# A routed feed-forward kernel: the pass that places the tokens is dissolved into the stages on either side of it

**Trace summary.** How to read it: one execution, slowest core, us unless ns; L and a number is a source line. 1 busy time by engine, 2 the same in 40 slices (tenths; PEclk the granted TensorE clock), 3 DMA queues, 4 the chain that set the end, 5 groups by cost and what they waited for, 6 DMA issues and landing times. The chain is left out here.

```text
span 4878.0 us, 100485 instructions
## 1 busy us (share of the span) xinstructions
PE 4442.2 (91%) x27994; PEld 3573.9 (73%) x27997; DVE 2716.9 (56%) x8171; ACT 2084.5 (43%) x4288; POOL 2548.3 (52%) x2445
## 2 busy tenths in 40 slices
PE   7959997999996999999999999997959799999998
PEld 6848886888885666666666666666848688888777
DVE  5654442333334777877777777775654333333355
ACT  2325532333332555555555555562325333333322
POOL 7925403455553445544554555547926545644355
PEclk9979998999997999999999999998979899999999
DMA  7737623333333445545554545434527533333277
GB/s 253 239 119 229 202 89 109 118 120 129 125 122 94 143 148 151 151 138 153 145 154 135 156 146 150 147 108 156 173 78 254 179 118 118 131 126 122 72 239 226
DMA packets 531008, 727.69 MB, mean 149 GB/s; under 512 B 43600, under 2 KB 390224, under 8 KB 530768
## 3 DMA queue, kind: packets, MB, share of 16 engines
q1 hardware_dynamic: 478544, 557.25, 37.4%
q0 software_dynamic: 52224, 167.82, 10.3%
HBM read 430.77 MB, written 292.03 MB: 148 GB/s over the span
## 5 line engine op out<-in xcount | busy, mean ns | idle before, releaser
L1998 DVE CUSTOM_DVE_ANT_0 at_masked<-at_psS,at_beyond 128x256 f32<-128x256 f32 (+1 forms) x2048 | 909.2, 485 | 312.2 <-PE at_psS L2119 282.3
L1879 ACT ACTIVATE at_probT<-at_psT 128x384 f32<-128x384 f32 x1024 | 454.4, 491 | 259.1 <-PE at_psT L2137 257.0
L1876 ACT ACTIVATE at_probT<-at_psT 128x512 f32<-128x512 f32 x512 | 305.8, 598 | 448.8 <-PE at_psT L2134 448.8
L2119 PE MATMUL at_psS<-at_k_st,at_q_st 96*128 96x256 f32 (+1 forms) x2048 | 484.2, 319 | 7.1 <-DMA at_q_st<-stack_d 5.3
L1806 POOL TENSOR_SCALAR_AFFINE_SELECT at_probT<-at_probT 128x512 f32<-128x512 f32 x384 | 245.3, 639 | 465.0 <-ACT at_probT L1879 367.9
L2119 PEld LDWEIGHTS at_psS<-at_k_st,at_q_st 96*128 96x128 f32 x2048 | 390.3, 195 | 46.0 <-DVE at_nmax L1998 12.8
L2137 PE MATMUL at_psT<-at_q_st,at_k_st 98*128 98x384 f32 x1024 | 388.9, 381 | 8.0 <-ACT at_probT L1879 4.8
L2149 PE MATMUL at_psC<-at_probT,at_v_col 128*32 128x256 f32 (+1 forms) x4096 | 386.7, 449 | 5.5 <-POOL at_probT L1810 1.7
L1810 POOL TENSOR_SCALAR_AFFINE_SELECT at_probT<-at_probT 128x512 f32<-128x512 f32 x384 | 243.6, 634 | 237.4 <-ACT at_probT L1876 237.4
L2137 PEld LDWEIGHTS at_psT<-at_q_st,at_k_st 98*128 98x128 f32 x1024 | 203.2, 199 | 81.3 <-ACT at_probT L1879 67.0
L2134 PE MATMUL at_psT<-at_q_st,at_k_st 98*128 98x512 f32 x512 | 244.7, 479 | 12.7 <-DMA at_q_st<-at_mT_lo 11.6
(11 more groups left out here) (429 smaller groups left out, 14031.1 us busy)
## 6 DMA issues: line engine op xcount, KB each, us to landing
stack_d<-at_pr_hi SPq DMA_DIRECT2D x128, 512.0 KB, 2.8
at_k_st<-stack_d SPq DMA_DIRECT2D x128, 384.0 KB, 4.3
at_q_st<-stack_d SPq DMA_DIRECT2D x256, 192.0 KB, 4.8
stack_d<-at_pr_lo SPq DMA_DIRECT2D x128, 256.0 KB, 3.1
grouped_d<-zeros SPq DMA_DIRECT2D x20, 1024.0 KB, 7.7
f2e_x<-grouped_d SPq DMA_DIRECT2D x148, 128.0 KB, 2.1
routed_d<-f2e_o SPq DMA_DIRECT2D x148, 128.0 KB, 1.7
f1e_x<-grouped_d SPq DMA_DIRECT2D x144, 128.0 KB, 2.1
```

What stands on the lines that cost most here:

```text
L1876: act.activation(probT[t][:, 2 * i:2 * i + 2, 0:2 * P], bank[:].rearrange("p (h q) -> p h q", h=2), ACT.Exp).then_inc(ex_ok, 1)
L1879: act.activation(probT[t][:, i, :], bank[:, 0:3 * P], ACT.Exp).then_inc(ex_ok, 1)
L1998: last = dve.tensor_tensor_reduce(masked[(S_AT[t] + i) % S_BANKS][:, n * 2 * P:n * 2 * P + w].rearrange("p (a c) -> p a c", c=P), psS[(S_A ...
L2119: last = pe.matmul(psS[(S_AT[t] + i) % S_BANKS][:, n * 2 * P:n * 2 * P + w], q_st[g][0:ROWS, head, t * P:(t + 1) * P], k_st[g][0:ROWS, hea ...
```

**Timings so far.**

| what | us |
|---|---|
| median of three runs | 4886.31 |
| profiled execution, its time / span | 4879.54 / 4878.0 |
| PE / DVE / ACT / POOL busy in the span | 4442.2 / 2716.9 / 2084.5 / 2548.3 |
| first stage of f1: PE, DVE, POOL busy between 30 and 130 | 85.40, 55.29, 79.67 of 100 |
| first stage of f2: PE, DVE, POOL busy between 3420 and 3520 | 93.37, 67.94, 96.90 of 100 |
| around the second stage of f1: PE busy between 275 and 350 | 12.02 + 6.08 + 0 + 0 + 2.87 = 20.97 of 75 |
| around the second stage of f2: PE busy between 3575 and 3650 | 7.03 + 5.27 + 0 + 0.90 + 7.53 = 20.73 of 75 |

**Reference program.**

```python
x = x + 0.5 * ffn(layernorm(x))          # f1
x = x + window_attention(layernorm(x))
x = x + 0.5 * ffn(layernorm(x))          # f2, same weights

def ffn(x):                              # 16384 tokens of 256, 32 experts, inner width 512
    shared_out = swiglu(x, shared weights)
    logits = x @ gate_w
    topk_ids, topk_val = argmax(logits), max(logits)
    xs = x * sigmoid(topk_val)
    order = argsort(topk_ids)            # tokens of one expert side by side
    routed = grouped swiglu(xs[order], weights of the expert)
    return shared_out + routed[inverse of order]
```

**Modification.** The second stage is gone. In the first stage POOL adds each tile's one-hot row to a running sum per partition (`add_up`), PE makes the ranks from that sum and from the one-hot rows with two bf16 matmuls per chunk (`count`, in the spare part of an output bank), and DVE picks the rank of each token (`rank`). The third stage takes the totals with one matmul, computes the first row of each expert (`first_places`), and places 16 tiles at a time (`places`, ahead of the first slice and in the next seven); the tables follow in chunks 2 and 3, and the sigmoid runs on ACT at its start. The scaling of the normalisation moves from POOL to DVE; POOL keeps the root. The zero fill of f1 is spread three parts to a group (two before, with four up front), and its 4 MB tail is issued after the groups. The loops of the third stage have six chunks written out ahead, four before.

```diff
 (first stage, SP)
                 def body(i):
                     for m in range(KI):
-                        at = at_slot(i, m + 2)
+                        at = at_slot(i, m + 1)
                         if at:
                             pass_on(*at)
...
-                pass_on(ZERO, 1)
+                each_group(sp, body)
                 if fill:
-                    for n in range(PER_GROUP * lead, s.PARTS):
-                        clear(n)
                     _, tail, zeros, filled = fill
                     tail = tail.rearrange("(p r) d -> p r d", p=P)
                     sp.dma_start(tail, zeros[:].unsqueeze(1).broadcast_to([P, tail.shape[1], D])).then_inc(filled, 16)
-                each_group(sp, body)
                 store(END)
 (first stage, POOL)
-                    for j in range(J):
-                        last = pool.tensor_scalar(xn[n][:, j, :], x[un][:, j, :], mv[n][:, j, 0:1], rstd[n][:, j:j + 1],
-                                                  ALU.subtract, ALU.mult)
-                    last.then_inc(xn_ok, 1)
+                def add_up(i, k):
+
+                    pool.wait_ge(oh_ok, seq(i, k) + 1)
                     for j in range(J):
+                        at = J * seq(i, k) + j
+                        pool.wait_ge(sums_ok, at + 1)
+                        pool.tensor_tensor(sums[:, ds(at + 1, 1), :], sums[:, ds(at, 1), :],
+                                           onehot[:, ds(chunk_of(i, k) * J + j, 1), :], ALU.add).then_inc(sums_ok, 1)
 (first stage, DVE)
+                def scale(i, k):
+                    n, u, un = seq(i, k), side(i, k), side(i, k, RING)
+                    dve.wait_ge(rstd_ok, n + 1)
+                    if positive(uses(i, k)):
+                        dve.wait_ge(xn_out[u], 16 * uses(i, k))
+                        dve.wait_ge(t_ok, n - 1)
+                    for j in range(J):
+                        last = dve.tensor_scalar(xn[u][:, j, :], x[un][:, j, :], mv[u][:, j, 0:1], rstd[u][:, j:j + 1],
+                                                 ALU.subtract, ALU.mult)
+                    last.then_inc(xn_ok, 1)
+
+                def rank(i, k, bank):
+                    n, c = seq(i, k), chunk_of(i, k)
+                    dve.wait_ge(rank_ps, n + 1)
+                    dve.tensor_tensor(hit[bank][:], psO[bank][:, J * E:2 * J * E].rearrange("p (j e) -> p j e", j=J),
+                                      onehot[:, ds(c * J, J), :], ALU.mult).then_inc(hit_ok, 1)
+                    dve.wait_ge(hit_ok, n + 1)
+                    dve.tensor_reduce(ranks[:, ds(c * J, J)], hit[bank][:], AX.X, ALU.add).then_inc(ranked, 1)
 (first stage, PE)
+                def count(i, k, bank, beside):
+
+                    n = seq(i, k)
+                    if not beside:
+                        bank_free(bank)
+                        former[bank] = []
+                    pe.wait_ge(sums_ok, J * n + J)
+                    out = psO[bank][:, J * E:2 * J * E].rearrange("p (j e) -> p j e", j=J)
+                    pe.matmul(out, ones_bf[:], sums[:, ds(J * n, J), :], start=True, stop=False)
+                    pe.matmul(out, upper_bf[:], onehot[:, ds(chunk_of(i, k) * J, J), :], start=False,
+                              stop=True).then_inc(rank_ps, 1)
+                    former[bank] = former[bank] + [(hit_ok, n + 1)]
 (third stage, POOL, DVE and PE)
                 def send(t):
                     pool.wait_ge(scaled_ok, t + 1)
+                    pool.wait_ge(place_ok, t // PART + 1)
...
+                def first_places():
+
+                    dve.wait_ge(made, 3)
+                    dve.wait_ge(total_ps, 1)
+                    step(dve.tensor_scalar(n_i[:], total, float(P - 1), None, ALU.add))
+                    step(dve.tensor_scalar(t_i[:], n_i[:], 7, None, ALU.arith_shift_right))
+                    step(dve.tensor_copy(t_e[:], t_i[:]))
+                    step(dve.tensor_tensor_scan(cum[:], t_e[:], zero[:].broadcast_to([P, E]), 0.0, ALU.add, ALU.add))
...
+                def places(n):
+
+                    ts, u = slice(n * PART, (n + 1) * PART), n % 2
+                    step(dve.tensor_tensor(starts[u][:], tokens.onehot[:, ts, :], start_of[:].unsqueeze(1).broadcast_to([P, PART, E]),
+                                           ALU.mult))
+                    step(dve.tensor_reduce(start[u][:], starts[u][:], AX.X, ALU.add))
+                    dve.tensor_tensor(place[:, ts], tokens.ranks[:, ts], start[u][:], ALU.add).then_inc(place_ok, 1)
...
+                if scatter:
+                    first_places()
+                    places(0)
                 lo_of(0, 0)
...
+                if scatter:
+                    pe.matmul(total, ones_bf[:], tokens.sums[:, NTL, :], start=True, stop=True).then_inc(total_ps, 1)
                 turn(0, 0, 0)
```

More of the change, by code:

```diff
@@ L8 @@
 from contextlib import ExitStack
+from dataclasses import dataclass
 import concourse.bass as bass
@@ L48, in __init__ @@
         self.HD = self.D // self.H
+@dataclass
+class Tokens:
+    onehot: object
+    top_logit: object
+    ranks: object
+    sums: object
+    tile_run: object
+    run_expert: object
+    run_end: object
+    more_quads: object
 def ds(start, size):
@@ L83, in semaphores, with lead_ffn @@
     return taken
-def lead_ffn(nc, s, tag, x_d, xn_d, y_d, per, lead, gate_w, shared_w, sw_hi, sw_lo, onehot, top_logit, ident, fill):
+def lead_ffn(nc, s, tag, x_d, xn_d, y_d, per, lead, gate_w, shared_w, sw_hi, sw_lo, tokens, ident, ones_bf, upper_bf, fill):
     with ExitStack() as ctx:
@@ L105, in lead_ffn @@
         J, KD, D, KI, I, CH, E = s.J, s.KD, s.D, s.KI, s.I, s.CH, s.E
-        assert per * lead == s.NCH and per in (2, 4) and lead % 2 == 0 and lead >= 8
+        onehot, top_logit, ranks, sums = tokens.onehot, tokens.top_logit, tokens.ranks, tokens.sums
+        assert per * lead == s.NCH and per == KI and lead % 2 == 0 and lead >= 8
         RING = 4
         LAST = lead - 1
-        PER_GROUP = s.PARTS // lead
+        PER_GROUP = (s.PARTS + lead - 1) // lead
+        assert PER_GROUP * (lead - 4) <= s.PARTS
         DOWN_AT = {1: (0, 1), 2: (2, 3)}
@@ L197, in lead_ffn @@
         idx = [sb(f"idx{u}", [P, J]) for u in range(2)]
+        hit = [sb(f"hit{u}", [P, J, E]) for u in range(2)]
         psT = [ps(f"psT{k}", [P, CH]) for k in range(KD)]
@@ L227, in lead_ffn @@
         oh_ok = sem("oh_ok")
+        sums_ok = sem("sums_ok")
+        rank_ps = sem("rank_ps")
+        hit_ok = sem("hit_ok")
+        ranked = sem("ranked")
         g_ps = sem("g_ps")
@@ L371, in _ @@
                 pool.wait_ge(consts, 2)
-                scale(START, 1)
-                scale(ZERO, 0)
+                root(START, 1)
+                root(ZERO, 0)
                 halves(START, 0, 0)
-                scale(ZERO, 1)
+                root(ZERO, 1)
+                add_up(START, 1)
                 each_group(pool, body)
+                add_up(END, 2)
+                add_up(END, 3)
                 add(END)
@@ L471, in body @@
                         dve.tensor_tensor(h[m % 2][:], act_g[m % 2][:], psU[m % 2][:], ALU.mult).then_inc(h_ok, 1)
+                        at = at_slot(i, m - 4)
+                        if at:
+                            rank(*at, m % 2)
                         at = at_slot(i, m - 2)
                         if at:
-                            route(*at)
+                            route(*at, m % 2)
                         dve.wait_ge(hhi_ok, KI * c + m + 1)
@@ L487, in _ @@
                 norm(ZERO, 1)
-                route(START, 1)
+                route(START, 1, 0)
                 each_group(dve, body)
[L490 to L494, removed]
+                rank(END, 0, 0)
+                route(END, 2, 0)
+                route(END, 3, 1)
+                rank(END, 2, 1)
+                rank(END, 3, 0)
+                dve.wait_ge(ranked, s.NCH)
             @block.tensor
@@ L500, in bank_free @@
                 def bank_free(bank):
-                    if bank in former:
-                        pe.wait_ge(*former[bank])
+                    for read in former.get(bank, ()):
+                        pe.wait_ge(*read)
                 def turn(i, k):
@@ L544, in body @@
                         back = group(i, -1)
[L545 to L548, removed]
+                        before = at_slot(back, -1)
+                        former[0] = [(lg_ok, seq(back, 2) + 1), (hit_ok, seq(back, 0) + 1)]
+                        former[1] = [(lg_ok, seq(back, 1) + 1)] + ([(hit_ok, seq(*before) + 1)] if before else [])
                     pe.wait_ge(lo_ok, c + 1)
@@ L743, in shared_ffn @@
-def shared_ffn(nc, s, tag, x_d, xn_d, y_d, first, count, sw_hi, sw_lo, place, ident, scatter=None, gather=None):
+                count(END, 2, 1, False)
+                count(END, 3, 0, False)
+def shared_ffn(nc, s, tag, x_d, xn_d, y_d, first, count, sw_hi, sw_lo, tokens, place, ident, ones_bf, scatter=None, gather=None):
```

(125 more changed lines are left out.)

202 lines of the change are left out of this document (34 added, 168 removed).

**Estimate beforehand.** The prediction took the kernel as bound by TensorE almost everywhere and, where the change acts, by a hole in its work; 80 + 6 - 4 = 82 us saved gave 4804 us, range 4774 to 4836.

**Outcome.** The kernel now needs 1.3% less time.

The changed kernel takes 4823.22 us (median of four runs, 4817.3 to 4834.61) against 4886.63 us before in the same comparison: a ratio of 0.9872, interval 0.9852 to 0.9893, or 63 us less.

What follows compares the result with a forecast made beforehand.

Steps and rivals of the forecast that it cites:

- 80 us from the two pauses: Between first and third stage: third stage's matmuls start near 309 instead of 350 us, 40 us saved in each feed-forward.
- The third stage's own start: After the stage boundary: loading, transposing and splitting the third stage's first chunk stays, about 12 us.
- the first places, set at 2 us on the path: Start of the third stage: computing the first places ahead of the first split adds 2 us.
- The first stage wins 3 us in each feed-forward: First stage: the limit passes from POOL to DVE, so only 3 us are won per feed-forward, two rank matmuls per chunk included.
- One scaling took 427 ns and not 524: First stage: DVE takes on 128 scalings at up to 524 ns, 67 us over some 255 us.
- not 95 to 100: First stage: DVE, at 67.64 of 100 us before, ends at 95 to 100 per cent with scalings and ranks.
- The ranks had been counted as DVE's busy time of 18 us in all: First stage: the ranks add about 18 us of work to DVE.
- 4 us for the late 4 MB tail of the zero fill: In f1: the late tail stands ahead of the last store in its queue and takes back about 4 us.

**Why the prediction was right in its outcome, and where its steps missed.**

The main cause, stated outright: the change takes a chain on VectorE of some 45 us out of TensorE's way in each feed-forward. In the profile TensorE's pause between the first stage and the shared stage behind it fell from 62.7 to 15.2 us in the first feed-forward and from 62.6 to 14.7 in the second. With 43.6 us of VectorE work of no use put back at that point in both, the pauses went to 55.1 and 54.6 us and the kernel from 4823.2 to 4909.4 us, 26 us slower than the kernel before: the pauses account for 80 of these 86 us.

The forecast was 4804 us within 4774 to 4836, and 4823.2 us were measured. Step by step:

- *80 us from the two pauses.* The mechanism was right and the term was too small: 95.4 us. The third stage's own start had been set at 12 us, read from a window of 15 us; in the timeline it is 8.4 us from its first load to its first gate matmul (295.13 to 303.53), and it was 8.3 in the kernel before (341.68 to 350.01). And the first places, set at 2 us on the path, are ready at 298.5 us, before the loaded tokens let the transposes begin at 299.0.
- *The first stage wins 3 us in each feed-forward, because the limit passes from POOL to DVE.* This step failed. From first gate matmul to last matmul it grew from 260.1 to 266.1 us and from 247.1 to 266.2 us (the first of these starts 5 us earlier, so it ends only 1 us later). Nor was it the scaling that filled DVE: moved alone into the old kernel, it made these stages shorter, 252.9 and 244.1 us, and the kernel took 4864.0 us against 4878.8 (ratio 0.9965, interval 0.9954 to 0.9977). One scaling took 427 ns and not 524, and DVE is busy 83.6 of 100 us, not 95 to 100. The cost is in what was added beside it: with the rank matmuls and the rank instructions left out of the changed kernel, the stages took 255.4 and 254.4 us, so the ranks cost 10.7 and 11.8 us; the rest of the 22.1 us between the scaling alone and the changed kernel in the second feed-forward stays with the sums and the new order, which no run parted. The ranks had been counted as DVE's busy time of 18 us in all, and so they measure (215.1 us busy against 197.2 without them); left out was what they do to TensorE. In the second feed-forward it is busy 5.2 us longer with them, 6.6 us go in waits for POOL's sums and 5.4 in waits in front of output matmuls that the profile puts down to nothing; its waits for output banks that DVE still reads fell, from 12.6 to 4.8 us.
- *4 us for the late 4 MB tail of the zero fill.* Too much: the first feed-forward has the tail, the second has none, and their pauses are 15.2 and 14.7 us. What the spread fill may have given was not in the sum: in the first feed-forward TensorE once waits 12.6 us for a scaled chunk in the kernel before and 12.4 with the scaling alone, both with the old fill, and 2.8 us at most in the changed kernel. No run changed the fill alone.
- *Nothing said of attention.* Its code is the same, yet in the profiled execution it took 28.9 us more, from 1766.7 to 1795.6 us up to the next stage's first transpose. Together with 17.9 us in the second first stage this is most of why 95.4 us became 44.9 us of span there. The other three executions of the changed kernel were 10 to 17 us shorter than the profiled one, so less was lost in them; where, their times alone do not tell.

That the total came out within the range is in part luck. In the profiled execution 15 us too little from the pauses and 4 us too much for the tail stood against 25 us in the first stages (6 of gain forecast, 18.9 lost up to their last matmuls) and 28.9 us in attention, on which the forecast had nothing.

One thing looked like the reason for the longer first stage and was at most a small part of it. 13 of 32 multiplies of the top mask took up to 1.86 us in the second feed-forward where 0.29 us is usual; one of them, for example, ended at 3404.10 us, right behind a tensor operation of POOL that ended at 3403.96. The Trainium skill, page "SBUF — State Buffer", section "Who interferes with whom", says that a VectorE instruction with two SBUF inputs contends with a GpSimd instruction that reads SBUF. The trace agrees: with one input in PSUM all 32 took 0.29 us. Yet the stages only went from 266.1 to 264.5 and from 266.2 to 263.1 us, and the kernel got no faster (4826.2 us); that edit also gives a bank back one instruction later, and the waits for it rose from 4.8 to 8.2 us, so a few microseconds more may lie in the collisions.

**What to carry to other kernels.**

A stage in which one engine runs a chain while TensorE stands still is worth nearly its whole length: here the chain took 45 us and its going shortened the pause by 47.5. Its place in the profile is a run of windows of 15 us with TensorE at zero and the clock at 0.50; measure what remains of the boundary from the timeline, not from such windows. When such work is dissolved into a stage where TensorE is busy 94 of 100 us, count what it adds to TensorE, its busy time and the waits for each new dependent step, and not only the busy time of the engine that takes the work: here it was 9.0 us more busy and 13.0 more idle than with the scaling alone. When a large change is judged by one profile, compare the stages whose code did not change as well: here attention moved by 28.9 us, more than the first stages did.

**What the runs showed of the hardware that was not expected.**

The loop of attention was the same in all eight kernels. Between the starts of its first and its last matmul into the bank at_psM it took 1749.0 us in the kernel before and 1749.2 with the scaling alone, but 1766 to 1800 us in the changed kernel and the five experiments made from it, one profiled execution each; the longest is the kernel without the ranks. The stage in the kernel before, then in the changed kernel (us, then the busy us of PE, PEld, DVE, ACT and POOL, then TensorE's granted clock, the DMA share and GB/s):

```profile
1556.00:3305.30 1749.30, 1632.70 (x11136) 1114.63 (x11136) 1347.86 (x5330) 961.13 (x2049) 896.97 (x1329) 0.98 0.50 144
```

```profile
1512.20:3294.20 1782.00, 1649.67 (x11136) 1128.20 (x11136) 1346.24 (x5330) 963.01 (x2049) 898.16 (x1329) 0.96 0.49 142
```

Of the 32.7 us between them, 17.0 are TensorE's busy time, for the same 11136 matmuls at a mean clock of 0.96 and not 0.98. The other 15.7 are idle time, and 10.0 of them the wait for one small result of DVE (at_mT_lo, 29.7 to 39.7 us). It stands behind a stall of DVE at each turn of the loop, in which DVE waits for nothing that the profile shows: 2.2 us in 12 turns before, 3.1 us in 12 turns after, 27.3 us in all and not 38.0 when 25 one-element memsets stood ahead of the loop. The sum of the stalls does not set the time: with the scaling alone there are two in each turn, of about 2.1 and 1.1 us, as much as in the changed kernel, and attention took 1749.2 us.

```profile
DVE at_masked L2002 <- issue: 39.2, 25, 2.4
```

TensorE itself stalls 4.6 us in 11 turns when semaphore increments stand ahead of the loop on every engine, and 4.9 us in 9 turns when the ranks, two stages ahead of it in the program, are left out. In the turn of the changed kernel shown below TensorE has a gap of 3.16 us, and the granted clock is at the lower of its two levels, 0.50, from 2212 to 2216 us. In a turn of the kernel before, the gap was 3.06 us and the clock 0.83 and 0.74 in the 8 us from 2240.

The turn of the changed kernel's loop at 2208 us, on DVE:

```profile
2207.41 0.73 DVE L1983 TENSOR_SCALAR at_xn<-at_x,at_mv,at_rstd 128x256 f32<-128x256 f32 x2
2211.16 0.42 DVE L2043 CUSTOM_DVE_ANT_0 at_masked<-at_psS,at_beyond 128x256 f32<-128x256 f32 x1 [3.02 <-issue]
```

And the queue that fetched instructions in attention, of the changed kernel (packets, MB, share):

```profile
q14 instruction: 107, 0.88, 0.2%
```

Fetches of 0.88 MB / 107 = 8 KB go on during the loop. The Trainium skill, page "Runtime: NRT & Kernel Launch", section "Instruction fetch mechanics", says that a taken branch to a target outside the engine's window of instructions forces a fetch before execution goes on. The stalls at the turn of the loop agree with it in kind, but no row here ties a fetch to a stall. The Trainium skill, page "Runtime: NRT & Kernel Launch", section "Instruction fetch mechanics", also says that the instructions are refilled in blocks of 16 KiB. The measured packets of this queue are of 8 KB, those of the other instruction queue in the same window of 16 (18 packets, 0.29 MB). Why the stall grows or moves to another engine with the program ahead of the loop stays open: putting each engine's loop back at its old place, counted in blocks of 128 instructions, brought DVE's stall down and TensorE's up, and attention took 1786.7 us. How much of the 17 to 51 us is chance between executions is not settled either, as each kernel has one profile.
